# Swapping the two bodies of a run-time branch: the general-mask body first, the last-64-keys body falling through

## What was changed

On TensorE, ScalarE, GpSimd and VectorE the test is turned round: `If(general == 1)` with the general body, then `Else` with the body for the last 64 keys. With the flag at 0 the engine now jumps at the start of the branch, over the general body, and runs from the end of its own body straight into the next stage. Work that both bodies need at their start is placed in relation to the jump: TensorE's warm-up products go ahead of the flag's load; ScalarE's first conversions of weights and context go ahead of the branch; VectorE's first statistics go into both bodies, behind the jump. The program of the DMA queue's engine is as before. The bodies themselves are the same but for these lines.

```diff
@@ TensorE
+            pe.wait_ge(sem["warm_set"], 1)
+            for _ in range(WARM):
+                mm = pe.matmul(bank[7][:], warm[:, 0:P], warm[:], start=True, stop=True)
+            mm.then_inc(sem["warm_mm"], 1)
             pe.wait_ge(sem["flag_done"], 1)
             general = pe.value_load(flag_i[0:1, 0:1], min_val=0, max_val=1)
-            with pe.If(general == 0):
-
-                pe.wait_ge(sem["warm_set"], 1)
-                for _ in range(WARM):
-                    mm = pe.matmul(bank[7][:], warm[:, 0:P], warm[:], start=True, stop=True)
-                mm.then_inc(sem["warm_mm"], 1)
-                first_keys()
...
-            with pe.Else():
+            with pe.If(general == 1):
                 pe.sem_inc(sem["g_pe"], 1)
...
+            with pe.Else():
+                first_keys()
+                pe.wait_ge(sem["ident_in"], 16)
+                values(0, 0)
...
+                features(("aq", 0, 0))
+                outputs(4 * NQ - 1)
             pe.end_ifs()
             for m in range(1, KC):
                 features(("aq", 0, m))
@@ ScalarE
-            with act.If(general == 0):
-                for c in range(KC):
-                    first_weight(c)
-                    act.wait_ge(sem[f"c0_in{c}"], 16)
-                    act.activation(c_hi[:, 0, c, :], c_stage[:, c, :], ACT.Copy).then_inc(sem["c0_hi_done"], 1)
+            for c in range(KC):
+                first_weight(c)
+                act.wait_ge(sem[f"c0_in{c}"], 16)
+                act.activation(c_hi[:, 0, c, :], c_stage[:, c, :], ACT.Copy).then_inc(sem["c0_hi_done"], 1)
+            with act.If(general == 1):
+                act.wait_ge(sem["c0_hi_done"], KC)
+                act.sem_inc(sem["g_act"], 1)
...
+            with act.Else():
                 split_w("xv")
@@ GpSimd
-            with pool.If(general == 0):
+            with pool.If(general == 1):
+                pool.sem_inc(sem["g_b"], 1)
...
+            with pool.Else():
                 for c in range(KC):
                     pool.wait_ge(sem["c0_hi_done"], c + 1)
@@ VectorE
-            for t in range(4):
-                statistics(0, t)
-            scale(0, 0)
...
+            def first_statistics():
+
+                for t in range(4):
+                    statistics(0, t)
+                scale(0, 0)
+                scale(0, 1)
+                for t in range(4, NT):
+                    statistics(0, t)
+                dve.wait_ge(sem["biasx_in"], 16)
...
-            with dve.If(general == 0):
+            with dve.If(general == 1):
+                dve.sem_inc(sem["g_dve"], 1)
+                first_statistics()
...
+            with dve.Else():
...
+                first_statistics()
                 for t in range(4):
                     low(0, t)
```

More of the change, by code:

```diff
@@ L629, in _ @@
                 features(("aq", 0, 0))
+            with pe.Else():
+                first_keys()
+                pe.wait_ge(sem["ident_in"], 16)
+                values(0, 0)
+                turn(0, 0)
+                turn(0, 1)
+                values(0, 1)
+                turn(0, 2)
+                turn(0, 3)
+                values(0, 2)
+                turn(0, 4)
+                values(0, 3)
+                for m in range(KC):
+                    features(("xq", 0, m))
+                    if m < 3:
+                        turn(0, 5 + m)
+                features(("xq", 1, 0))
+                features(("xq", 1, 1))
+                for n in range(4 * NQ):
+                    scores(n)
+                    filler(FIRST[n])
+                    if n >= 1:
+                        probabilities(n - 1)
+                    filler(SECOND[n])
+                    if n >= 1:
+                        outputs(n - 1)
+                    if n >= 14:
+                        turn(1, n - 14)
+                turn(1, 2)
+                probabilities(4 * NQ - 1)
+                turn(1, 3)
+                features(("aq", 0, 0))
+                outputs(4 * NQ - 1)
             pe.end_ifs()
@@ new lines, in _ @@
+            with act.If(general == 1):
+                act.wait_ge(sem["c0_hi_done"], KC)
+                act.sem_inc(sem["g_act"], 1)
+                split_w("xv")
+                act.wait_ge(sem["bias_in"], 32)
+                split_w("xq")
+                for t in range(NT):
+                    turned_hi(0, t)
+                for j in range(8):
+                    m, half = j % 4, j // 4
+                    act.wait_ge(sem["t_mm"], j + 1)
+                    act.activation(q_t[:, m, half * 512:(half + 1) * 512], bank[j % 4][:], ACT.Identity,
+                                   bias=bias_col[:, 0, m:m + 1]).then_inc(sem["t_ev"], 1)
+                with act.Fori(0, NPAIR) as i:
+                    p0 = i * PE_N + 1
+                    for c in range(NCH):
+                        act.wait_ge(sem["g_pe"], p0 + 3 * c + 1)
+                        for m in range(KC):
+                            ins = act.activation(g_k[:, m, :], bank[0][:, m * P:(m + 1) * P], ACT.Identity, bias=bias_col[:, 1, m:m + 1])
+                        ins.then_inc(sem["g_act"], 1)
+                    act.wait_ge(sem["g_dve"], i * DVE_N + 1 + NCH + 1)
+                    act.activation(g_s[:], g_s[:], ACT.Exp, scale=SCALE).then_inc(sem["g_act"], 1)
+                    for c in range(NCH):
+                        act.wait_ge(sem["g_pe"], p0 + 3 * NCH + c + 1)
+                        act.activation(g_pt[:, c, :], bank[5][:], ACT.Copy).then_inc(sem["g_act"], 1)
+                    act.wait_ge(sem["g_pe"], p0 + PE_N)
+                    for b in range(2):
+                        for h in range(HG):
+                            rows = slice(h * DH, (h + 1) * DH)
+                            ins = act.activation(o_t[rows, :, bass.ds(i * 2 * S + b * S, S)],
+                                                 bank[6 + b][rows, :].rearrange("p (g n) -> p g n", g=KC)[:, :, h * S:(h + 1) * S], ACT.Copy)
+                    ins.then_inc(sem["g_act"], NCH)
+                act.drain().then_inc(sem["t_ev"], 4 * NQ)
+                act.wait_ge(sem["g_act"], NPAIR * ACT_N + 1)
+                act.activation(xt_hi[:], o_t[:], ACT.Copy).then_inc(sem["o_hi"], NQ)
+                split_w("xo")
+                split_w("aq")
+                for t in range(4):
+                    turned_hi(1, t)
+                out_t(("aq", 0, 0), 2, q_t)
@@ L923, in _ @@
                 outputs_hi(NQ - 1)
[L924 to L961, removed]
-                for t in range(4):
-                    turned_hi(1, t)
-                out_t(("aq", 0, 0), 2, q_t)
@@ L1128, in _ @@
             general = pool.value_load(flag_i[0:1, 0:1], min_val=0, max_val=1)
-            with pool.If(general == 0):
+            with pool.If(general == 1):
+                pool.sem_inc(sem["g_b"], 1)
+                split_w("xv")
+                inv_std(0, slice(0, 4))
+                inv_std(0, slice(4, NT))
+                split_w("xq")
+                pool.wait_ge(sem["bias_in"], 32)
+                pool.wait_ge(sem["t_ev"], 8)
+                with pool.Fori(0, NPAIR) as i:
+                    pool.wait_ge(sem["g_pe"], i * PE_N + 1)
+                    block_queries(lambda b: bass.ds(i * 2 * S + b * S, S)).then_inc(sem["g_q"], 1)
+                    for c in range(NCH):
+                        pool.wait_ge(sem["g_c_in"], 16 * (i * NCH + c + 1))
+                        if c >= 1:
+                            pool.wait_ge(sem["g_pe"], i * PE_N + 1 + 3 * c)
+                        pool.tensor_tensor(g_chi[:], g_ctx[:], ones[:].unsqueeze(1).broadcast_to([P, KC, P]), ALU.mult).then_inc(sem["g_hi"], 1)
+                        pool.wait_ge(sem["g_hi"], i * NCH + c + 1)
+                        pool.tensor_tensor(g_clo[:], g_ctx[:], g_chi[:].bitcast(F32), ALU.subtract).then_inc(sem["g_b"], 1)
+                    pool.wait_ge(sem["s_inv"], i + 1)
+                    for c in range(NCH):
+                        r = g_s[:, c, :].rearrange("p (e k) -> p e k", k=CK)
+                        ins = pool.tensor_tensor(r, r, row_inv[:, 0, 0:8].unsqueeze(2).broadcast_to([P, 8, CK]), ALU.mult)
+                    ins.then_inc(sem["g_pool"], 1)
+                pool.wait_ge(sem["o_hi"], NQ)
+                pool.tensor_tensor(xt_lo[:], o_t[:], xt_hi[:].bitcast(F32), ALU.subtract).then_inc(sem["o_lo"], NQ)
+                split_w("xo")
+                split_w("aq")
+                for t in range(6):
+                    tile_std(1, t)
+            with pool.Else():
                 for c in range(KC):
@@ L1157, in _ @@
                 output_low(NQ - 1)
[L1158 to L1186, removed]
             pool.end_ifs()
@@ L1359, in nan_for_no_key @@
                 dve.wait_ge(sem["maskn_done"], first + 4)
-            with dve.If(general == 0):
+            with dve.If(general == 1):
+                dve.sem_inc(sem["g_dve"], 1)
+                first_statistics()
+                for t in range(NT):
```

(103 more changed lines are left out.)

## What the kernel has to compute

```python
x = x + xattn(layernorm(x), ctx, ctx, mask)    # 16 heads of 32; scores where mask == 0 become -inf
x = x + attn(layernorm(x))                     # one head of 512
x = x + ffn(layernorm(x))                      # 16-head attention + sum of the 2 best of 8 experts

def xattn(Q, K, V, mask):
    q, k, v = Q @ Wq.T + bq, K @ Wk.T + bk, V @ Wv.T + bv          # split into 16 heads
    scores = jnp.where(mask == 0, -jnp.inf, q @ k.T / np.sqrt(32))
    return (softmax(scores) @ v) @ Wo.T + bo

# the inputs: the mask is 0 for the first keys of each sequence and 1 for at most its last 64
mask = jnp.where(jnp.arange(257) < lenS2, 0, 1)                    # lenS2 = 257 - randint(0, 65)
```

## Baseline

| what | value |
|---|---|
| median of the timed runs | 478.78 us |
| the profiled execution: its own time, its span | 481.1 us, 479.3 us |
| mean granted TensorE clock | 0.971 |
| busy: TensorE / its weight loads | 444.8 us (93%) / 356.4 us (74%) |
| busy: VectorE, ScalarE, GpSimd | 234.2, 164.1, 223.7 us |
| chain that ended last | PE 73%, DVE 7%, POOL 6%, issue 6%, DMA 4% |
| instructions | 12323 |

### One profiled run, no edit

The page is one execution under the profiler, slowest core; times in us unless marked ns, Lnnn a source line. Parts: engine busy times, 40 slices in busy tenths (PEclk is TensorE's granted clock), DMA queues, the critical chain, the costliest instruction groups (busy, mean ns, idle before and its releaser), DMA issues.

```text
span 479.3 us, 12323 instructions
## 1 busy us (share of the span) xinstructions
PE 444.8 (93%) x5372; PEld 356.4 (74%) x5372; DVE 234.2 (49%) x445; ACT 164.1 (34%) x235; POOL 223.7 (47%) x212
## 2 busy tenths in 40 slices
PE   5789999999999996699999979999899999999881
PEld 3678888888887884588888748888787888777661
DVE  3393835454444676022206682265143344557477
ACT  4444243342414222333331013231433344637510
POOL 4654065737221722615044230425678878226880
PEclk9999999999999998699999989999999999999895
DMA  7922004200000200312022121114567898231553
GB/s 237 402 116 88 1 8 172 92 1 3 3 3 3 91 1 1 91 62 88 3 88 90 44 88 45 42 47 144 204 220 259 274 309 277 92 111 49 165 152 133
DMA packets 17004, 51.51 MB, mean 107 GB/s; under 512 B 2832, under 2 KB 3248, under 8 KB 14256
## 3 DMA queue, kind: packets, MB, share of 16 engines
q1 hardware_dynamic: 13744, 40.15, 23.6%
q0 software_dynamic: 3200, 10.49, 7.0%
HBM read 40.14 MB, written 10.49 MB: 106 GB/s over the span
## 4 chain that ended last, share of the span: by engine, by line
PE 73%; DVE 7%; POOL 6%; issue 6%; DMA 4%; ACT 1%; SPq 1%; POOLq 0%; ACTq 0%; DVEq 0%
PE bank L398 21%; PE bank L400 20%; PE bank L399 20%; PE bank L483 3%; PE bank L507 2%; POOL back L1226 2%; DMA w_stage<-weights_dram 2%; PE bank L762 2%; DMA g_rows<-xn_rows_dram,row_token 2%; POOL w_lo L1096 2%; PE bank L442 2%; PE bank L492 1%; DVE stats L1275 1%; DVE xt_lo L1294 1%; POOL f_p L1205 1%
## 5 line engine op out<-in xcount | busy, mean ns | idle before, releaser
L1096 POOL TENSOR_TENSOR w_lo<-w_stage,w_hi 128x512 fp32r<-128x512 f32 x56 | 74.2, 1357 | 61.0 <-ACT w_hi L819 60.9
L398 PE MATMUL bank<-xt_hi,w_hi 128*128 128x512 f32 x160 | 66.4, 415 | 8.6 <-DVE xt_lo L1294 4.8
L400 PE MATMUL bank<-xt_hi,w_lo 128*128 128x512 f32 x160 | 64.9, 405 | 0.0
L399 PE MATMUL bank<-xt_lo,w_hi 128*128 128x512 f32 x160 | 64.7, 404 | 0.0
L1119 POOL TENSOR_TENSOR p_rows<-p_rows,row_inv 128x512 f32<-128x512 f32 x16 | 16.9, 1055 | 72.7 <-DVE row_inv L1383 72.7
L398 PEld LDWEIGHTS bank<-xt_hi,w_hi 128*128 128x128 f32 x160 | 31.4, 196 | 15.9 <-DVE xt_lo L1294 5.9
L398 PE MATMUL bank<-w_hi,gt_hi 128*128 128x512 f32 x96 | 39.8, 415 | 1.3 <-DVE gt_lo L1728 1.3
L398 PE MATMUL bank<-w_hi,xt_hi 128*128 128x512 f32 x96 | 40.8, 425 | 0.0
L1728 DVE TENSOR_TENSOR gt_lo<-bank,gt_hi 128x512 fp32r<-128x512 f32 x24 | 16.5, 691 | 48.9 <-ACT gt_hi L1051 48.8
L842 ACT ACTIVATE q_t<-bank,bias_col 128x512 f32<-128x512 f32 x24 | 16.5, 688 | 68.8 <-PE bank L400 68.8
L399 PE MATMUL bank<-w_lo,xt_hi 128*128 128x512 f32 x96 | 38.4, 400 | 1.4 <-issue 1.4
(11 more groups left out here) (183 smaller groups left out, 935.5 us busy)
## 6 DMA issues: line engine op xcount, KB each, us to landing
w_stage<-weights_dram SPq DMA_DIRECT2D x14, 1024.0 KB, 5.0
y_rows_dram<-y_rows SPq DMA_DIRECT2D x24, 256.0 KB, 4.2
c_stage<-ctx_tail_dram SPq DMA_DIRECT2D x3, 1024.0 KB, 5.3
e_stage<-weights_dram SPq DMA_DIRECT2D x3, 1024.0 KB, 5.2
x<-x_in_dram SPq DMA_DIRECT2D x8, 256.0 KB, 7.3
xn_rows_dram<-xn SPq DMA_DIRECT2D x8, 256.0 KB, 2.0
b_exp<-b_experts_dram SPq DMA_DIRECT2D x8, 256.0 KB, 6.2
out_dram<-x SPq DMA_DIRECT2D x8, 256.0 KB, 2.2
```

Source lines behind the costliest of these rows:

```text
L398: pe.matmul(out, l_hi(c), r_hi(c), start=(c == 0), stop=False)
L399: pe.matmul(out, l_hi(c), r_lo(c), start=False, stop=False)
L400: mm = pe.matmul(out, l_lo(c), r_hi(c), start=False, stop=(c == KC - 1))
L1096: ins = pool.tensor_tensor(w_lo[:, k, c, :], stage[:, c, :], w_hi[:, k, c, :].bitcast(F32), ALU.subtract)
```

## On the chip

Faster: a run takes 1.5% less time than it did.

The changed kernel takes 473.88 us (median of four runs, 473.54 to 475.49) against 479.26 us for the kernel before in the same set of runs (four runs, 478.45 to 480.59). The ratio on record is 0.9851, with a 95% interval of 0.9811 to 0.9892, so the kernel is faster; the ratio of the two medians is 0.9888, in the upper part of that interval. The profiled executions have spans of 479.3 and 473.7 us.

What follows compares the result with a forecast made beforehand. The prediction took TensorE to set the time where the change acts. From 478.8 us it subtracted 3.7 for the gap and 1.5 for the clock, and added 1.0 for the start: 474.6 us, range 472.4 to 477.2.

Steps and rivals of the forecast that it cites:

- the 3.74 us were the jump: End of the branch taken: TensorE's 3.74 us idle is its jump over the general-mask body; falling through removes it.
- the gap lay on the path: End of the branch: TensorE sets the time there, so the 3.74 us removed count in full.
- the clock returns sooner: Products behind the branch: unbroken work restores full clock sooner, gaining 1.5 us, some 7 products at 0.2 us less each.
- the jump at the start would leave a loss of 1 us: Start of kernel: jump moved there, much of it hidden; slower fetch or falling clock may leave 1 us loss.
- The later start: First key products: begin at about 10.5 to 11.5 instead of 8.51 if the moved jump costs the same 3.74 us.
- The feared slower case: Start: all 48 first key products at half clock, 9.6 us, ending at about 484 us; any slower result given 0.05.

## Afterwards

### Why the prediction was right in its mechanism and too low in its gain

**The main cause.** In the old order TensorE had to jump from the end of its body over the general-mask body, and stood idle there for 3.74 us; in the new order it runs straight on, and no idle time is left. With the gap went the half clock behind it: the next 36 products took 8.30 us instead of 11.12. With TensorE's program alone put into the new order the kernel took 473.85 us, like the whole change (473.88); with that program alone put back it took 481.86, beside 479.95 for the kernel before on the same chip.

**That the 3.74 us were the jump: right, and it is the distance that counts.** The prediction took the idle time for the jump, because nothing that the profile shows released it. With the general body left out, and the jump kept, the idle time was 0.23 us. The Trainium skill, "Runtime: NRT & Kernel Launch", section "Instruction fetch mechanics", says that a taken branch to a target outside the engine's current window forces a DMA fetch of the target before execution goes on. The traces agree: the near jump left 0.23 us of idle time and the far one 3.74. In the kernel before, one instruction queue loaded a block (0.02 MB) from 193.2 us on, within the idle time of 192.5 to 196.2. Between 4 and 11.2 us the same queue loaded a block in the three kernels whose TensorE jumps there, and none in the three others.

**That the gap lay on the path: right.** The projection products, which come after those 36, begin 5.79 us earlier (201.56 instead of 207.35), and from there the kernel takes as long as before (272.14 and 271.95 us), so the gain comes through whole.

**That the clock returns sooner: right in kind, too small behind the branch.** The forecast was 1.5 us, from some 7 products at 0.2 us less each. Before, 14 of the 36 products behind the branch ran at the slow pace (some 0.43 us apart); now none does, and the 36 take 8.30 us instead of 11.12, which is 2.82 us less. The granted clock there is 1.00 in place of 0.50 in the stretch from 196 to 200 us. Against that, the 12 products ahead of the end of the branch took 1.10 us more, because the low stretch that follows an earlier wait of 2.92 us began sooner. That leaves 1.72 us, near the forecast, but in part by luck: it is not shown that the 1.10 us belong to the change. In the kernel before with the general body left out, where nothing was moved to the start, these products also took 6.24 us. With a gap of 3.96 us made by an ordinary wait, without a jump, the clock was at 0.50 behind it again and the projection products began at 207.58. So the idle time brings the low clock, whether a jump or a wait made it.

**That the jump at the start would leave a loss of 1 us: wrong, and this is the mis-sized term of the sum.** The later start came as foreseen (10.5 to 11.5 us forecast): the first key products began at 10.73 instead of 8.51, and they stood 0.43 us apart, the pace of half clock, until 15.5. But TensorE used to wait later for the low part of the value weights (2.61 us, GpSimd) and for normalised rows (1.35 us, VectorE). It now reaches these places after their data are there, and at the first score products it is level (55.12 us against 55.28). At the first product of group "aq" it was 0.33 us ahead (187.02 against 187.35) and not 1 us behind. The prediction counted the first wait as slack and left out the second. With the general body left out, and no jump at the start, the key products began at 8.45; with TensorE's program alone in the new order they began at 11.16. The projection products followed at 202.19 and 202.12: the 2.7 us were absorbed. Put at 1.0 us of loss and measured as 0.33 us of gain, that one term explains 1.3 of the 1.4 us between the 4.2 us forecast and the 5.60 us by which the spans differ. The 0.33 us themselves are within the scatter: in the traces of the three kernels with the jump at the start this product begins between 186.56 and 187.62 us. What is shown is that a loss of 1 us is absent, not that the jump at the start gains anything.

**The time.** The forecast was 474.6 us with a range from 472.4 to 477.2. The median of 473.88 us lies in it. Set against the runs of the kernel before, the ratio of 0.9851 (0.9811 to 0.9892) is a larger gain than the 0.9913 that 474.6 of 478.78 makes; applied to 478.78 it gives 471.7 us, below the range. The 5.60 us of the two traces are a ratio of 0.988, like that of the two medians (0.9888), and inside the interval; the gain that 0.9851 holds beyond them is not explained by the traces.

**The feared slower case** (all 48 first key products at half clock, 484 us) did not come: the products stood 0.43 us apart until 15.5 us and 0.23 after, and even that loss was absorbed.

### What to carry to other kernels

Put the body of a run-time branch that is taken in practice last, so that it falls through into the next stage, and let the far jump happen ahead of places where the engine waits for data anyway. A gap at TensorE should be priced with the slow products behind it: here 3.74 us of idle time brought 2.82 us of slower products with it. Before a pause at the start is booked as a loss, sum up all later waits of that engine up to the point where the order of the work is fixed again, and not only the next one.

### What the hardware showed that was not expected

- A jump over a short body left 0.23 us of idle time, one over the long body 3.74 us, and 4.8 us in one execution of another kernel with the same jump. One instruction block (0.02 MB) started to load within the 3.74 us, two within the 4.8 us.
- ScalarE and GpSimd took their jumps over the general body at the same place without idle time to be seen: in the kernel before, ScalarE's next conversion began at 193.90, behind one that ran for 1.06 us, and GpSimd's next work, at 196.38, followed at once on an operation of 2.35 us. That a running operation hides the jump there is a guess that no run tests.
- At the start the pause between the warm-up products and the first key products was 3.74 us (4.01 and 3.89 us in the two other kernels with this jump), and the products behind it ran 0.43 us apart for some 4.8 us. In the kernel before, 0.33 us behind the warm-up, they ran 0.23 us apart. Moved ahead of the jump, the warm-up no longer served its purpose.
